# A fused attention and mixture-of-experts block: value tiles in the place of a missing projection tile, attended products in one block, four value buffers

## Chip, cores and metric

One core of one Trainium2 chip. The metric is the device time of one execution of the program in microseconds, median of several runs. Engines are named as the profile does: PE is TensorE, DVE VectorE, ACT ScalarE, POOL GpSimd, SP SyncE (which issues DMAs here).

## What is computed

Cross-attention with 16 heads over 32 batches of 100 queries and (by the causal mask) 100 keys, a residual, then a mixture of 16 experts with a shared expert over the 3200 rows, and a second residual. Cut to what matters:

```python
def attention(Q, K, V, WQ, WK, WV, Wfc, bfc):    # Q: 32 x 100 x 512, K = V: 32 x 722 x 512
    q, k, v = Q @ WQ.T, K @ WK.T, V @ WV.T       # each split into 16 heads of 32
    scores = einsum('bhqd,bhkd->bhqk', q, k) / sqrt(32)
    attn = softmax(where(tril, scores, -inf))
    y = einsum('bhqk,bhkd->bhqd', attn, v)
    return y @ Wfc.T + bfc
x = x + attention(layernorm(x), ctx_1024, ctx_1024, WQ, WK, WV, Wfc, bfc)
x = x + ffn(layernorm(x), gate_w, Wg, Wu, Wd, Ws_g, Ws_u, Ws_d)   # top-k experts, gelu(g) * u, shared expert
```

Matrix products are made in three passes of reduced-precision halves (hi x hi, hi x lo, lo x hi), so every product needs its operands split into a high half (a copy by ACT) and a low half (a subtraction on DVE or POOL).

## The kernel before

The program has two phases. `attention` writes the rows after attention, their norm and the router's logits to HBM; `feed_forward` begins when it has ended and is not touched by the change.

Attention runs in 35 steps, n = 0 to 34, each engine with its own list of work per step (`step(n)`, one function for each engine), tied together by semaphores. Step n makes the scores of batch n and finishes batch n - 1. On PE, in order: the scores of batch n (line 889, into bank A); the turns (transposes) of the normalised probabilities of batch n - 1 in four pieces of four heads (line 872, `p_turn`), two of them, into the two banks B; the output projection of a tile of 128 rows, if one is complete (`project`, into bank D); a first chunk of the keys or queries of the next group of four batches (`kq`, 12 matrix products of 400 columns, lines 81 to 83, into a bank B); the other two turns (into bank A); the router's logits of an older tile; the turn of a normed tile (line 899); the attended products of batch n - 1 for turned pieces 0 and 1 (line 926, `attend`), a second chunk, the attended products for pieces 2 and 3; last, a tile of values (`values`, 128 rows, into bank D as well).

A batch has 100 rows and a tile 128, so the two don't run in step: `o_tile(n)` gives the projection tile of step n (none in steps 0 to 2, 6, 11, 15, 20, 24, 29 and 34), `v_tile(n)` the value tile (none in steps 3, 8, 12, 17, 21, 26 and from 30 on). Chunks exist up to step 27. A value tile is copied to SBUF by ACT (`vt_copy`) and then placed by SP's DMAs, batch by batch, into the ring of VB value buffers (`place_values`, line 359), each piece once the ring's buffer has been read:

```python
for m, r0, r1, q0, q1 in pieces_of(tile):
    ge(sp, PV_full, m - VB + 1)
    sp.dma_start(v[m % VB][q0:q1, :], vt[tile % 2][r0:r1, :]).then_inc(v_in[tile % 2], 16)
```

The softmax of batch n goes through four engines: DVE adds mask and row scale to half the heads (line 714, `masks`), takes the peaks (line 725) and scales them (line 727, both in `peaks`); ACT takes the exponentials (line 597, four calls of four heads) and their sums; DVE inverts the sums (line 732, `invert`); POOL multiplies (line 481, `normalise`). DVE also copies the turned pieces to SBUF (line 736, `p_copy`), adds the residual (line 748) and makes the statistics of both norms (`ln1`, `ln2`). POOL also adds the bias to the rows of x (line 488, `add_bias`, which waits for SP's load of `xres`), makes the low halves of the context and of x (line 88) and the inverse roots (`rstd1`, `rstd2`). The attended rows go to SBUF as a high half (ACT, line 526) and a low half (DVE, line 88, yT_lo), and the next scores wait for the latter, as they write over the same bank.

Of the kernel before, what the change touches and what calls it, by code (L numbers as in the profile page):

```python
# [21 lines left out]
P = 128  # L22
# [3 lines left out]
KC = D // P  # L26
HC = P // DK
TOK = B * SQ
GB = 4
# [73 lines left out]
def attention(nc, t, handover):  # L103
    ctx = ExitStack()
    with ctx:
# [3 lines left out]
        def sem(name):  # L109
            return ctx.enter_context(nc.semaphore(name))  # L110

        CR, CX, YR, VB = 2 * GT, 96, 2 * P, 3
        w = {m: Halves(ctx, nc, "w" + m, [P, KC, D]) for m in "qvo"}
        w["k"] = handover.tokens
        xin = sb("xin", [P, KC, D])
# [205 lines left out]
        def _(sp):  # L321
# [59 lines left out]
                load_slice(GB + m, "x")  # L381
            load_x(GB)
            load_xres(0)

            def step(n):
                g, b = divmod(n, GB)
                tile, turned, routed = o_tile(n), o_tile(n - 1), o_tile(n - 2)
                if v_tile(n - 1) is not None:
                    place_values(v_tile(n - 1))
                if turned is not None:  # L390
                    sp.wait_ge(xn2_done, turned + 1)
                    sp.dma_start(t.xn2[ds(turned * P, P), :], xn2[:, :]).then_inc(xn2_out, 16)
                if has(n + GB + 1):
                    load_x(n + GB + 1)
                for m in ctx_steps(n):
                    if m + 2 < B:
                        load_slice(m + 2, "c")
                for m in x_steps(n):
                    if m + 2 < B:
                        load_slice(m + 2, "x")  # L400
                if tile is not None:
                    sp.wait_ge(x2_done, tile + 1)
                    sp.dma_start(t.x2[ds(tile * P, P), :], x2[:, tile % 2, :]).then_inc(x2_out[tile % 2], 16)
                    if tile + 1 < NT:
                        load_xres(tile + 1)
                if routed is not None:
                    store_logits(routed)
                if n == GB * (NG - 2) + 2:
                    sp.wait_ge(ctx_lo, B)
                    sp.wait_ge(xT_lo, B)  # L410
                    sp.dma_start(handover.unit, t.wgu[0, :, 0, :]).then_inc(handover.unit_in, 16)
                    sp.wait_ge(B_full, full("kq", NG - 1, KC - 1))
                    for i in range(2):
                        sp.wait_ge(x2T_out[i], 32 * (N0 // P // 2))
                    for dst, src in ((handover.tokens.hi, t.x2T_hi), (handover.tokens.lo, t.x2T_lo)):
                        sp.dma_start(dst[:, :, :].bitcast(f32), src[:, :, 0:N0]).then_inc(handover.tokens_in, 16)
                if turned is not None:
                    store_turned(turned)
                if n == B + 2:
                    store_logits(o_tile(n - 1))  # L420

# [10 lines left out]
        def _(pool):  # L432
# [69 lines left out]

            def step(n):
                tile = o_tile(n)
                if tile is not None:
                    add_bias(tile)
                if has(n - 1):
                    normalise(n - 1, 1)
                for m in ctx_steps(n):
                    ctx_low(m)  # L510
                for m in x_steps(n):
                    x_low(m)
                if tile is not None:
                    rstd2(tile)
                if has(n) and n % GB == GB - 1 and n < B - 1:
                    rstd1(n // GB + 1)
                if has(n):
                    normalise(n, 0)

            for n in range(B + 3):  # L520
                step(n)
# [2 lines left out]
        def _(act):  # L524
# [95 lines left out]
            def step(n):  # L620
                g, b = divmod(n, GB)
                now = chunks_of(n)
                turned, routed = o_tile(n - 1), o_tile(n - 2)
                for m in ctx_steps(n):
                    ctx_high(m)
                for m in x_steps(n):
                    x_high(m)
                if turned is not None:
                    scale_x2(turned)
                if has(n):  # L630
                    exponentials(n, 0)
                for i in now[0:1]:
                    kq_copy(g + 1, i)
                if routed is not None:
                    logits_in(routed)
                if has(n):
                    exponentials(n, 1)
                if turned is not None:
                    x2T_high(turned)
                if has(n):  # L640
                    exponentials(n, 2)
                for i in now[1:2]:
                    kq_copy(g + 1, i)
                if has(n - 1):
                    act.wait_ge(PV_full, n)
                    ge(act, O_full, last_tile(n - 1) - 1)
                    for cols, rows in ring_pieces(n - 1):
                        last = copy(yT.hi[:, :, cols], attended_rows()[:, :, rows])
                    last.then_inc(y_hi, 1)
                if has(n):  # L650
                    exponentials(n, 3)
                if v_tile(n) is not None:
                    vt_copy(v_tile(n))
                for i in now[2:]:
                    kq_copy(g + 1, i)
                if n == B + 2:
                    logits_in(turned)

# [4 lines left out]
        def _(dve):  # L663
# [93 lines left out]
            def step(n):  # L757
                tile, turned = o_tile(n), o_tile(n - 1)
                if has(n):
                    masks(n, 0)  # L760
                if has(n - 1):
                    invert(n - 1, 1)
                    ge(dve, PV_full, n - 1)
                    for c in (0, 1):
                        p_copy(n - 1, c)
                if has(n):
                    masks(n, 1)
                    peaks(n, 0)
                if has(n - 1) and not chunks_of(n):
                    p_copy(n - 1, 2)  # L770
                    p_copy(n - 1, 3)
                if has(n):
                    peaks(n, 1)
                if tile is not None:
                    residual(tile)
                    ln2(tile)
                if has(n - 1) and chunks_of(n):
                    p_copy(n - 1, 2)
                    p_copy(n - 1, 3)
                if has(n + GB):  # L780
                    ln1(n + GB)
                if turned is not None:
                    x2T_low(turned)
                if has(n):
                    invert(n, 0)
                if has(n - 1):
                    dve.wait_ge(y_hi, n)
                    for cols, rows in ring_pieces(n - 1):
                        last = low_part(nc.vector, yT.lo[:, :, cols], attended_rows()[:, :, rows], yT.hi[:, :, cols])
                    last.then_inc(y_lo, 1)  # L790

            for n in range(B + 3):
                step(n)
# [2 lines left out]
        def _(pe):  # L796
# [114 lines left out]
                                   k == 0, k == KC - 1)  # L911
                last.then_inc(LG_full, 1)

            def attend(m, chunks):

                if has(m + 1):
                    pe.wait_ge(masked, 2 * (m + 1) + 2)
# [1 line left out]
                    pe.wait_ge(y_lo, m)  # L919
                for tile in range(SQ * m // P, last_tile(m) + 1):  # L920
                    pe.wait_ge(v_in[tile % 2], v_count(tile))
                for c in chunks:
                    pe.wait_ge(p_done, p_count(m, c))
                    for j in range(HC):
                        q = slice(DK * j, DK * (j + 1))
                        last = nc.tensor.matmul(A[q, 0, c * SQ:(c + 1) * SQ],
                                                v[m % VB][:, c * P + DK * j:c * P + DK * (j + 1)],
                                                pT[:, c, j * SQ:(j + 1) * SQ],
                                                start=True, stop=True, tile_position=(0, DK * j))
                if KC - 1 in chunks:  # L930
                    last.then_inc(PV_full, 1)

            def project(n, tile):

# [7 lines left out]
                                   c == 0, c == KC - 1)  # L942
                last.then_inc(O_full, 1)

            def step(n):
                g, b = divmod(n, GB)
                now = chunks_of(n)
# [5 lines left out]
                    p_turn(n - 1, 1)  # L953
                if tile is not None:
                    project(n, tile)
                for i in now[0:1]:
                    kq(g + 1, i)
                if has(n - 1):
# [4 lines left out]
                if turned is not None:  # L963
                    x2_turn(turned)
                if has(n - 1):
                    attend(n - 1, (0, 1))
                for i in now[1:2]:
                    kq(g + 1, i)
                if has(n - 1):
                    attend(n - 1, (2, 3))  # L970
                if v_tile(n) is not None:
                    before = [k for k in range(NT) if last_batch(k) <= n - 2]
                    ge(pe, x2_done, len(before))
                    pe.wait_ge(vt_done, v_tile(n))
                    values(v_tile(n))
                for i in now[2:]:
                    kq(g + 1, i)
                if n == B + 2:
                    router(n, turned)

# [576 lines left out]
```

## Time and profile before

| | |
|---|---|
| median of 3 runs | 1774.02 us (1773.19 to 1776.74) |
| the profiled execution's own time | 1773.24 us |
| its span, first to last instruction | 1771.6 us |
| PE busy | 1691.5 us (95%) |
| DVE, ACT, POOL busy | 856.5 us (48%), 777.9 us (44%), 452.4 us (26%) |
| mean granted PE clock | 0.987 |
| first instructions of feed-forward | 512.19 us |

The profile is of one execution. Busy shares are over the whole span, so they say little on one phase: attention is its first 512 us. A wait names the engine whose semaphore came last. The granted clock is 1.00 at 2.4 GHz and 0.50 at 1.2 GHz. Positions such as 290.14 are microseconds from the span's start.

### The profile page before, as it was taken

How to read it: one execution, taken by the hardware profiler on the slowest of the kernel's cores; microseconds unless marked ns; L12 is line 12 of the kernel's file. 1: busy time of each engine (PE TensorE's matmuls, PEld its weight loads, DVE VectorE, ACT ScalarE, POOL GpSimd, SP SyncE). 2: the span in 40 equal slices, each digit the busy share in tenths (PEclk: the TensorE clock that was granted, in tenths of full speed). 3: DMA queues.
4: the chain of work that ended last, by engine and by line, in shares of the span. 5: the costliest groups of instructions: out<-in, count | busy, mean ns of one | idle time of the engine just before them, and what ended most of it. 6: DMA issues, size and time to landing. Idle time of an engine off the chain costs nothing.

```text
span 1771.6 us, 29599 instructions
## 1 busy us (share of the span) xinstructions
PE 1691.5 (95%) x10896; PEld 1535.2 (87%) x10896; DVE 856.5 (48%) x1383; ACT 777.9 (44%) x2064; POOL 452.4 (26%) x516
## 2 busy tenths in 40 slices
PE   7899998999779999999999999999999999999997
PEld 6787877878658999999999999999999999999996
DVE  5676666667733332221245545445454555545441
ACT  4766666666632211111134444444444444444441
POOL 3455445444350040000011212112222220121111
PEclk9999999999979999999999999999999999999999
DMA  6354344344362242221245555445555554555521
GB/s 213 81 150 125 101 144 129 106 131 155 97 204 76 78 74 72 72 71 59 83 146 172 146 157 159 147 149 158 155 149 157 155 150 143 158 154 160 154 42 18
DMA packets 143389, 223.82 MB, mean 126 GB/s; under 512 B 40522, under 2 KB 78398, under 8 KB 143294
## 3 DMA queue, kind: packets, MB, share of 16 engines
q1 hardware_dynamic: 126494, 183.93, 33.2%
q0 software_dynamic: 16800, 38.60, 9.8%
q8 instruction: 61, 1.00, 0.2%
q14 instruction: 34, 0.28, 0.0%
HBM read 170.32 MB, written 45.60 MB: 122 GB/s over the span
## 4 chain that ended last, share of the span: by engine, by line
PE 69%; DVE 1%; ACT 1%; issue 0%; POOL 0%
PE psG L81 8%; PE psG L83 8%; PE psG L82 8%; PE psU L83 8%; PE psU L81 8%; PE psU L82 8%; PE psY L81 7%; PE psY L82 7%; PE psY L83 7%; PE psY L1272 1%; DVE h_lo L88 0%; DVE hg L1457 0%; ACT h_hi L1318 0%; ACT hg L1344 0%; POOL out L1188 0%
## 5 line engine op out<-in xcount | busy, mean ns | idle before, releaser
L1344 ACT ACTIVATE hg<-psG 128x384 f32<-128x384 f32 (+1 forms) x192 | 95.3, 496 | 599.5 <-PE psU L83 599.5
L1457 DVE TENSOR_TENSOR hg<-psU,hg 128x384 f32<-128x384 f32 (+1 forms) x192 | 108.2, 563 | 457.9 <-ACT hg L1344 457.9
L81 PE MATMUL psY<-dn_hi,h_hi 128*128 128x512 f32 x584 | 229.7, 393 | 1.8 <-DVE h_lo L88 1.8
L597 ACT ACTIVATE probs<-probs,peak 100x100 f32<-100x100 f32 x512 | 185.9, 365 | 103.5 <-DVE peak L727 103.5
L83 PE MATMUL psY<-dn_hi,h_lo 128*128 128x512 f32 x584 | 230.7, 395 | 0.0
L82 PE MATMUL psY<-dn_lo,h_hi 128*128 128x512 f32 x584 | 230.2, 394 | 0.0
L1174 POOL DMA_INDIRECT xg<-after_attention_normed,idx_gather x48 | 48.0, 1000 | 549.9 <-PE psY L1272 535.6
L88 DVE TENSOR_TENSOR gu_lo<-gu_raw,gu_hi 128x1024 fp32r<-128x1024 f32 x135 | 165.5, 1226 | 46.1 <-ACT gu_hi L1318 46.1
L88 DVE TENSOR_TENSOR h_lo<-hg,h_hi 128x384 fp32r<-128x384 f32 (+1 forms) x192 | 108.3, 564 | 121.9 <-ACT h_hi L1318 121.9
L1318 ACT ACTIVATE h_hi<-hg 128x384 fp32r<-128x384 f32 (+1 forms) x192 | 101.7, 530 | 128.4 <-DVE hg L1457 128.4
L1318 ACT ACTIVATE gu_hi<-gu_raw 128x1024 fp32r<-128x1024 f32 x135 | 141.4, 1047 | 0.7 <-DMA gu_raw<-in_wgu 0.7
L81 PE MATMUL psG<-wk_then_tokens_hi,gu_hi 128*128 128x384 f32 (+1 forms) x384 | 133.4, 347 | 5.6 <-DVE gu_lo L88 5.6
L83 PE MATMUL psG<-wk_then_tokens_hi,gu_lo 128*128 128x384 f32 (+1 forms) x384 | 131.8, 343 | 0.0
L82 PE MATMUL psG<-wk_then_tokens_lo,gu_hi 128*128 128x384 f32 (+1 forms) x384 | 131.6, 343 | 0.0
L81 PE MATMUL psG<-xT_hi,gu_hi 128*128 128x384 f32 x384 | 130.7, 340 | 0.0
L83 PE MATMUL psU<-wk_then_tokens_hi,gu_lo 128*128 128x384 f32 (+1 forms) x384 | 130.2, 339 | 0.0
L82 PE MATMUL psU<-wk_then_tokens_lo,gu_hi 128*128 128x384 f32 (+1 forms) x384 | 130.2, 339 | 0.0
L81 PE MATMUL psU<-wk_then_tokens_hi,gu_hi 128*128 128x384 f32 (+1 forms) x384 | 130.1, 339 | 0.0
L81 PEld LDWEIGHTS psY<-dn_hi,h_hi 128*128 128x128 f32 x584 | 109.8, 188 | 23.3 <-DVE h_lo L88 2.7
L83 PEld LDWEIGHTS psY<-dn_hi,h_lo 128*128 128x128 f32 x584 | 109.6, 188 | 23.4
L83 PE MATMUL psG<-xT_hi,gu_lo 128*128 128x384 f32 x384 | 129.3, 337 | 0.0
L82 PE MATMUL psG<-xT_lo,gu_hi 128*128 128x384 f32 x384 | 128.9, 336 | 0.0
(173 smaller groups left out, 3854.3 us busy)
## 6 DMA issues: line engine op xcount, KB each, us to landing
gu_raw<-in_wgu SPq DMA_DIRECT2D x135, 512.0 KB, 4.3
dn_raw<-in_wdn SPq DMA_DIRECT2D x136, 256.0 KB, 3.3
xin<-in_x SPq DMA_DIRECT2D x32, 200.0 KB
xres<-in_x SPq DMA_DIRECT2D x25, 256.0 KB, 3.6
after_attention<-x SPq DMA_DIRECT2D x25, 256.0 KB, 3.1
after_attention_normed<-xn SPq DMA_DIRECT2D x25, 256.0 KB, 2.6
normed_turned_hi<-x2T_hi SPq DMA_DIRECT2D x25, 256.0 KB, 2.7
normed_turned_lo<-x2T_lo SPq DMA_DIRECT2D x25, 256.0 KB, 2.9
```

Of the source, the lines that this page charges most:

```text
L81: nc.tensor.matmul(out, lhs.hi[li], rhs.hi[ri], start=first, stop=False)
L82: nc.tensor.matmul(out, lhs.hi[li], rhs.lo[ri], start=False, stop=False)
L83: return nc.tensor.matmul(out, lhs.lo[li], rhs.hi[ri], start=False, stop=last)
L88: return eng.tensor_tensor(lo, whole, hi.bitcast(f32), ALU.subtract)
L597: last = nc.scalar.activation(scores, scores, ACT.Exp, bias=peak[:, m % 2, h:h + 1], scale=DK ** -0.5, accum_out=total[:, m % 2, h:h + 1])
L1174: pool.indirect_dma_start(xg[:, i, :], None, t.xn2, bass.IndirectOffsetOnAxis(ap=idx_gather[:, i:i + 1], axis=0))\
L1272: last = nc.tensor.transpose(X[:, k * P:(k + 1) * P], xg[:, i, k * P:(k + 1) * P], ident[:, :])
L1318: return nc.scalar.activation(out, in_, ACT.Copy)
L1344: nc.scalar.activation(hg[:, f % 2, 0:n], G[f % 2][:, 0:n], ACT.Gelu).then_inc(gelu_done, 1)
L1457: nc.vector.tensor_tensor(hg[:, f % 2, 0:n], U[f % 2][:, 0:n], hg[:, f % 2, 0:n], ALU.mult)\
```

## The change

A value tile, where there is no projection in its step, is made in the projection's place and copied by ACT behind the first chunk; otherwise it stays at the step's end. The attended products of all four pieces go in one block ahead of the second chunk. The ring has four value buffers. Around that, the orders of ACT, DVE and POOL within a step are rewritten. SP places a value tile at the end of its step instead of at the start of the next one, which gives the same sequence on its queue.

```diff
-        CR, CX, YR, VB = 2 * GT, 96, 2 * P, 3
+        CR, CX, YR, VB = 2 * GT, 96, 2 * P, 4
...
 @block.gpsimd step(n)
+                if has(n - 1):
+                    normalise(n - 1, 1)
                 if tile is not None:
                     add_bias(tile)
-                if has(n - 1):
-                    normalise(n - 1, 1)
...
+                if has(n):
+                    normalise(n, 0)
                 if tile is not None:
                     rstd2(tile)
                 if has(n) and n % GB == GB - 1 and n < B - 1:
                     rstd1(n // GB + 1)
-                if has(n):
-                    normalise(n, 0)
...
 @block.scalar step(n)
                     exponentials(n, 0)
+                    exponentials(n, 1)
                 for i in now[0:1]:
                     kq_copy(g + 1, i)
+                if o_tile(n) is None and v_tile(n) is not None:
+                    vt_copy(v_tile(n))
+                if has(n):
+                    exponentials(n, 2)
                 if routed is not None:
                     logits_in(routed)
-                if has(n):
-                    exponentials(n, 1)
                 if turned is not None:
                     x2T_high(turned)
-                if has(n):
-                    exponentials(n, 2)
-                for i in now[1:2]:
-                    kq_copy(g + 1, i)
                 if has(n - 1):
                     act.wait_ge(PV_full, n)
...
                     exponentials(n, 3)
-                if v_tile(n) is not None:
+                for i in now[1:]:
+                    kq_copy(g + 1, i)
+                if o_tile(n) is not None and v_tile(n) is not None:
                     vt_copy(v_tile(n))
-                for i in now[2:]:
-                    kq_copy(g + 1, i)
...
 @block.vector step(n)
                     invert(n - 1, 1)
+                if has(n):
+                    peaks(n, 0)
+                if has(n - 1):
                     ge(dve, PV_full, n - 1)
                     for c in (0, 1):
                         p_copy(n - 1, c)
                 if has(n):
                     masks(n, 1)
-                    peaks(n, 0)
-                if has(n - 1) and not chunks_of(n):
+                if has(n - 1) and not (chunks_of(n) and (tile is not None or v_tile(n) is not None)):
                     p_copy(n - 1, 2)
                     p_copy(n - 1, 3)
                 if has(n):
                     peaks(n, 1)
                 if tile is not None:
                     residual(tile)
-                    ln2(tile)
-                if has(n - 1) and chunks_of(n):
+                if has(n - 1) and chunks_of(n) and (tile is not None or v_tile(n) is not None):
                     p_copy(n - 1, 2)
                     p_copy(n - 1, 3)
-                if has(n + GB):
-                    ln1(n + GB)
-                if turned is not None:
-                    x2T_low(turned)
                 if has(n):
                     invert(n, 0)
+                if tile is not None:
+                    ln2(tile)
...
                     last.then_inc(y_lo, 1)
+                if turned is not None:
+                    x2T_low(turned)
+                if has(n + GB):
+                    ln1(n + GB)
...
 @block.tensor
-            def attend(m, chunks):
+            def attend(m):
...
-                for c in chunks:
+                for c in range(KC):
...
-                if KC - 1 in chunks:
-                    last.then_inc(PV_full, 1)
+                last.then_inc(PV_full, 1)
...
+            def values_of(n):
+                before = [k for k in range(NT) if last_batch(k) <= n - 2]
+                ge(pe, x2_done, len(before))
+                pe.wait_ge(vt_done, v_tile(n))
+                values(v_tile(n))
...
                 if tile is not None:
                     project(n, tile)
+                elif v_tile(n) is not None:
+                    values_of(n)
...
                 if has(n - 1):
-                    attend(n - 1, (0, 1))
-                for i in now[1:2]:
+                    attend(n - 1)
+                for i in now[1:]:
                     kq(g + 1, i)
-                if has(n - 1):
-                    attend(n - 1, (2, 3))
-                if v_tile(n) is not None:
...
-                    values(v_tile(n))
-                for i in now[2:]:
-                    kq(g + 1, i)
+                if tile is not None and v_tile(n) is not None:
+                    values_of(n)
```

DVE in step 17 (mask of half 0 to the second copies of the turned pieces), before:

```order
L714 SCALAR_TENSOR_TENSOR probs<-psA,mv,mask_sb 100x800
L732 RECIPROCAL total<-total 100x8
L736 COPY pT<-psB 100x400 x2
L714 SCALAR_TENSOR_TENSOR probs<-psA,mv,mask_sb 100x800
L725 TENSOR_REDUCE peak<-probs 100x8
L727 TENSOR_SCALAR peak<-peak 100x8
L725 TENSOR_REDUCE peak<-probs 100x8
L727 TENSOR_SCALAR peak<-peak 100x8
L748 TENSOR_TENSOR x<-psD,xres 128x512
L753 BN_STATS stats<-x 128x6
L755 BN_AGGR mv<-stats 128x2
L736 COPY pT<-psA 100x400 x2
```

and in the changed kernel:

```order
L714 SCALAR_TENSOR_TENSOR probs<-psA,mv,mask_sb 100x800
L732 RECIPROCAL total<-total 100x8
L725 TENSOR_REDUCE peak<-probs 100x8
L727 TENSOR_SCALAR peak<-peak 100x8
L736 COPY pT<-psB 100x400 x2
L714 SCALAR_TENSOR_TENSOR probs<-psA,mv,mask_sb 100x800
L725 TENSOR_REDUCE peak<-probs 100x8
L727 TENSOR_SCALAR peak<-peak 100x8
L748 TENSOR_TENSOR x<-psD,xres 128x512
L736 COPY pT<-psA 100x400 x2
L732 RECIPROCAL total<-total 100x8
L753 BN_STATS stats<-x 128x6
```

The peaks of half 0 (reduction and scaling) moved from behind the second mask to the place ahead of the first copies of turned pieces, and the inverting of half 0 ahead of the statistics of the second norm.

POOL in step 18 (probs<-probs,total is the normalising, xres<-xres,bias_sb the bias), from the end of step 17, before:

```order
L488 TENSOR_TENSOR xres<-xres,bias_sb 128x512
L481 TENSOR_TENSOR probs<-probs,total 100x800
L88 TENSOR_TENSOR cT_lo<-craw,cT_hi 128x4x100
L469 TENSOR_SCALAR mv<-mv 128x1
L471 TENSOR_TENSOR mv<-mv,half 128x1
L472 TENSOR_SCALAR offset<-mv 128x1
L475 TENSOR_TENSOR offset<-offset,mv 128x1
L481 TENSOR_TENSOR probs<-probs,total 100x800
```

and in the changed kernel:

```order
L482 TENSOR_TENSOR probs<-probs,total 100x800
L489 TENSOR_TENSOR xres<-xres,bias_sb 128x512
L88 TENSOR_TENSOR cT_lo<-craw,cT_hi 128x4x100
L482 TENSOR_TENSOR probs<-probs,total 100x800
L470 TENSOR_SCALAR mv<-mv 128x1
L472 TENSOR_TENSOR mv<-mv,half 128x1
L473 TENSOR_SCALAR offset<-mv 128x1
L476 TENSOR_TENSOR offset<-offset,mv 128x1
```

The normalising of half 1 stands ahead of the bias and the low half of the context, and that of half 0 ahead of the four instructions of the second norm, where it stood behind them.

## Rows read from the trace of the kernel before

**Rows 1.** The page, its first line: span and number of instructions.

```profile
span 1771.6 us, 29599 instructions
```

**Rows 2.** Windows: start:end, length, busy us of each engine, PEclk, DMA share, GB/s.

```profile
158.00:162.00 4.00, 4.00 (x16) 3.38 (x15) 3.97 (x8) 0.00 (x0) 0.00 (x0) 0.58 1.12 310
...
362.50:366.50 4.00, 4.00 (x28) 3.69 (x28) 1.84 (x5) 2.03 (x9) 3.04 (x5) 0.57 0.40 129
...
520.00:1760.30 1240.30, 1238.52 (x6548) 1150.80 (x6547) 523.32 (x775) 454.90 (x751) 206.83 (x224) 1.00 0.43 124
```

**Rows 3.** Waits of PE, 61 to 441.5 us: total us, times, longest us.

```profile
PE psA L872 <- POOL probs L481: 13.7, 6, 4.0
PE psA L889 <- DVE yT_lo L88: 10.0, 7, 2.3
PE psB L81 <- DVE pT L736: 5.8, 6, 1.0
```

**Rows 4.** Timeline of PE, steps 17 to 19: start us, us, what, idle before.

```profile
277.50 0.96 PE L889 MATMUL psA<-kT,qT 32*100 32x100 f32 x32
...
279.07 0.47 PE L81 MATMUL psD<-wo_hi,yT_hi 128*128 128x512 f32 x1
...
281.90 0.35 PE L81 MATMUL psB<-cT_hi,wk_then_tokens_hi 128*128 128x400 f32 x1
...
284.07 0.85 PE L872 MATMUL psA<-ident,probs 100*100 100x100 f32 x8
...
288.14 0.55 PE L926 MATMUL psA<-pT,v 100*32 100x100 f32 x16
...
290.14 0.96 PE L889 MATMUL psA<-kT,qT 32*100 32x100 f32 x32 [1.45 <-DVE yT_lo L88]
...
300.93 1.29 PE L872 MATMUL psA<-ident,probs 100*100 100x100 f32 x8 [4.02 <-POOL probs L481]
...
310.74 0.96 PE L889 MATMUL psA<-kT,qT 32*100 32x100 f32 x32
...
325.57 0.96 PE L889 MATMUL psA<-kT,qT 32*100 32x100 f32 x32
```

**Rows 5.** Timeline of POOL, steps 17 and 18.

```profile
279.77 1.52 POOL L481 TENSOR_TENSOR probs<-probs,total 100x800 f32<-100x800 f32 x1 [2.92 <-DVE total L732]
...
298.13 1.26 POOL L488 TENSOR_TENSOR xres<-xres,bias_sb 128x512 f32<-128x512 f32 x1 [8.01 <-DMA xres<-in_x]
...
299.35 1.52 POOL L481 TENSOR_TENSOR probs<-probs,total 100x800 f32<-100x800 f32 x1
```

**Rows 6.** SyncE's queue: one row of its waits, one of its timeline.

```profile
SPq L359 <- PE psA L926: 53.6, 6, 9.1
...
278.23 11.25 SPq L359 DMA_DIRECT2D v<-vt  x3
```

**Rows 7.** Timeline of PE, first and last steps.

```profile
48.59 0.89 PE L872 MATMUL psB<-ident,probs 100*100 100x100 f32 x8 [1.48 <-POOL probs L481]
...
475.19 1.57 PE L889 MATMUL psA<-kT,qT 32*100 32x100 f32 x32 [4.05 <-DVE yT_lo L88]
...
488.63 1.57 PE L872 MATMUL psB<-ident,probs 100*100 100x100 f32 x8 [5.37 <-POOL probs L481]
```

**Rows 8.** Timeline of POOL, step 31.

```profile
487.06 1.52 POOL L481 TENSOR_TENSOR probs<-probs,total 100x800 f32<-100x800 f32 x1
```

**Rows 9.** Timeline of DVE, steps 4 and 17.

```profile
92.45 2.54 DVE L727 TENSOR_SCALAR peak<-peak 100x8 f32<-100x8 f32 x1
...
278.53 1.05 DVE L714 SCALAR_TENSOR_TENSOR probs<-psA,mv,mask_sb 100x800 f32<-100x800 f32 x1 [2.56 <-PE psA L889]
...
281.49 0.98 DVE L725 TENSOR_REDUCE peak<-probs 100x8 f32<-100x800 f32 x1
...
282.50 0.85 DVE L727 TENSOR_SCALAR peak<-peak 100x8 f32<-100x8 f32 x1
```

**Rows 10.** Line 727: duration in ns min/median/max, first and last start.

```profile
L727 DVE TENSOR_SCALAR peak<-peak x64: 170/172/2544, 42.4 to 483.7; 100x8 f32<-100x8 f32 x64
```

More of the change, by code:

```diff
@@ L383, in _ @@
             load_xres(0)
+            place_values(0)
             def step(n):
@@ L387, in step @@
                 tile, turned, routed = o_tile(n), o_tile(n - 1), o_tile(n - 2)
-                if v_tile(n - 1) is not None:
-                    place_values(v_tile(n - 1))
                 if turned is not None:
@@ L418, in step @@
                     store_turned(turned)
+                if v_tile(n) is not None:
+                    place_values(v_tile(n))
                 if n == B + 2:
@@ L965, in step @@
                 if has(n - 1):
-                    attend(n - 1, (0, 1))
-                for i in now[1:2]:
+                    attend(n - 1)
+                for i in now[1:]:
                     kq(g + 1, i)
-                if has(n - 1):
-                    attend(n - 1, (2, 3))
-                if v_tile(n) is not None:
-                    before = [k for k in range(NT) if last_batch(k) <= n - 2]
-                    ge(pe, x2_done, len(before))
-                    pe.wait_ge(vt_done, v_tile(n))
-                    values(v_tile(n))
-                for i in now[2:]:
-                    kq(g + 1, i)
+                if tile is not None and v_tile(n) is not None:
+                    values_of(n)
                 if n == B + 2:
```

## The prediction

> **What bounds the kernel now.** I read the page first: 1771.6 us of span [rows 1], in which TensorE (PE) works almost throughout. The feed-forward phase is out of the question: from 520.0 to 1760.3 us PE is busy for 1238.5 of 1240.3 us [rows 2], and the diff does not touch it. What is won or lost in attention, before 512 us, shows in full in the time. So the view that matters is PE's waits in the attention steps. From 61 to 441.5 us they are three groups [rows 3]: 13.7 us before the second half of the probability turns (line 872, six times, released by POOL's normalising), 10.0 us before the scores (line 889, seven times, released by VectorE's low half of the attended rows), 5.8 us before a key/query chunk (line 81 into psB, six times, released by DVE's copy of the turned probabilities). PE loses more than it waits: after the longer stalls the granted clock reads 0.57 or 0.58 over 4 us [rows 2] (four such stretches; the rows show the first and the last), which is mostly the 1.2 GHz level. Each costs 4 x 0.43 = 1.7 us, 6.9 us together.
>
> The timeline says where the waits come from. Undisturbed, a step with everything in it (step 19, 310.74 to 325.57) takes 14.83 us; step 18 took 20.60 [rows 4]. In step 18, PE waited 4.02 us for POOL's normalising of batch 17 at 299.35; POOL had sat 8.01 us in the add of the bias ahead of it, waiting for xres to land [rows 5]. xres was late because SyncE stood in the placing of value tile 14 from 278.23 for 11.25 us, waiting for the attended products (53.6 us in six such places) [rows 6]: with three buffers, the third piece of a tile that spreads over three batches needs a buffer that the running step is still reading. The 5.8 us are the six steps without a projection: nothing stands between the turns and the chunk. Most of the 10.0 us are the six steps without a value tile: nothing stands between the second half of the attended products and the next scores. In step 17 that half began at 288.14 and the scores at 290.14, 1.45 us of it waiting [rows 4].
>
> **What the change removes.** All against the profiled execution's 1773.24 us, 0.78 under the median of the three runs.
> 1. Score waits, 10.0 us. Products and copies need the 2.0 us from 288.14 to 290.14 [rows 4]; now the second chunk lies between, 2.17 us by the first one's length (281.90 to 284.07). The products' second half no longer waits for that chunk, so from that half on PE has 0.55 us of products and a chunk in front of the scores, 2.7 us for a chain of 2.0: covered.
> 2. Turn waits, 13.7 us. The fourth buffer lets SyncE go on at once, so xres lands early, and normalising now precedes the bias. Either alone is enough.
> 3. Chunk waits, 5.8 us. A value tile in the projection's place covers the DVE copies as the projection (279.07 to 281.90, 2.83 us) does elsewhere.
> 4. The slow-clock stretches behind the stalls, 6.9 us.
> 5. Each of these 18 waits also costs the pipeline's refill: step 18's excess of 20.60 - 14.83 = 5.77 us is 4.02 + 1.7 and hardly more, but the chunk-wait steps run some 0.2 us past their wait. I take 0.2 x 18 = 3 us (0 to 4).
> 6. Ends. In step 1 PE waited 1.48 us for the first normalising [rows 7]; with exponentials 0 and 1 ahead of the chunk copy that shortens, and value tile 2 covers the copies: 2 us (0 to 3). In the last steps PE waited 5.37 us at 488.63 for the normalising at 487.06, which stood in POOL's order behind the second norm's root [rows 7, 8]. Now it comes first, and inverting comes before the norm on DVE. Counted through, it starts 9 us after its scores (475.19), not 11.9: 3 us, and about 1 of slow clock behind it; against that, step 28 has no chunk to cover the later second mask: -0.7. I take 3 (0 to 5).
>
> Sum of gains: 10.0 + 13.7 + 5.8 + 6.9 + 3 + 2 + 3 = 44 us (36 to 48).
>
> **What it adds.** The peak of half 0 moves ahead of the copies. That starts the exponentials 2.5 us earlier but brings a hazard. Count in step 17 from its scores at 277.50: DVE's mask begins at 1.03 [rows 9], its inverting follows, and this releases POOL's normalising, from 2.27 to 3.79 (279.77, 1.52 us) [rows 5]. The reduction, now next on DVE, begins some 0.15 us before the normalising and takes 1.0 (281.49 to 282.50), so the small scaling of the peak (line 727) starts at 3.12, inside the normalising, in every step. This instruction has a median of 172 ns and a maximum of 2544 [rows 10]; the long ones are those that begin while POOL works: at 282.50 it took 0.85 us, until POOL's instruction ended, and at 92.45 it took 2.54, over three POOL instructions one behind the other [rows 9]. Of the 64, 16 lasted 0.56 us or more; where another POOL instruction was ready at the boundary, I count 11 entries and 5 misses.
> The price: if the scaling gets in at the first boundary, it ends at 3.85, the first copy at 4.3, and the chunk at 4.40 (281.90) hardly waits. If it misses, it runs on behind the bias add (1.26 us [rows 5]) to 5.1, and the chunk starts at 5.7: 1.28 us in each of 20 projection steps, about 0.9 in the six others: 0 to 31 us. I take 5 in 16, 10 us.
> The Trainium skill ("SBUF — State Buffer", section "Who interferes with whom") says that VectorE in a two-port mode, which this scaling can enter, and GpSimd hold a shared port pair by an exclusive lock, whoever issues first for the whole instruction. The rows agree on the blocking, not on its length: 2.54 us spans three instructions. By the rule of one instruction this term would be nothing and the forecast about 1737.
> Next, the turned copies of chunks 2 and 3 on DVE now must be done before one block of products instead of around a chunk. With the peak of half 1 held up by POOL's low halves of x in ten projection steps, the copies end, counted on with the same durations, at 8.9 to 9.9, against products that PE could begin 1.2 to 2 us behind the second turns (284.07, so 6.57): 0 to 1.4 us each, 2 to 12 us in all; I take 6, about the middle, as both outcomes of the same lock are in the trace.
> Last, the norm statistics of the next batch are now DVE's last work, and the group's inverse root on POOL comes behind them; at steps 3, 11 and 15, which become short, the next mask waits about 0.7 us: 2 us (0 to 3). The value copies, and SyncE's order, which stays the same, cost nothing: ScalarE copies a value tile while PE works on scores and turns, as before; only if ScalarE fell behind by PE's next chunk, 2.2 us, would it show.
>
> Sum of costs: 10 + 6 + 2 = 18 us (2 to 46). Net: -26. 1773.2 - 26 = 1747.
>
> **Rivals.**
> (a) The scaling nearly always gets in at the first boundary. For: 11 of 16 do. Costs fall to about 4 us: -40, 1733.
> (b) It nearly always misses. The one boundary in the trace with normalising in front and work behind is the start of the long case at 92.45, a miss; steps repeat the same timing, so they may all go alike. Costs about 35: -9, 1764.
> (c) Slower. It misses two boundaries each time, as at 92.45, and ends behind one POOL instruction more, about 1 us later by the 2.54 us over three: 2.3 us before each of 26 chunks, 60 us against 44 of gain: +16, 1789. It decides from 1.7 us a step on. Against: one case in sixteen rode that far.
> (d) The change doesn't do what it says: SyncE stays late for another reason, or ScalarE's new place for the logits copy delays the attended copy, so that turn and score waits come back (24 us plus slow clock): no change, 1773. Against: in step 19 no queue is late, and the wait named at line 359 is the buffer's.
>
> **How the numbers follow.** Forecast (some boundaries missed) 0.55, (a) 0.20, (b) 0.13, (c) 0.06, (d) 0.06. A measurement can tell about 0.2%, 3.5 us. Forecast, (a) and (b) are faster: 0.88; (d) is the same: 0.06; (c) slower: 0.06. The range takes in the forecast's bounds, most of (a) and (b): 1731 to 1764; left out are (c), (d) and the tails.
>
> **What would show it.** Right: PE's waits before line 889 and before the second turns are gone between 61 and 430 us; line 359 waits for attended products no longer; the clock stays at 1.00 to the last steps; a step like 18 takes about 15 us. The lock: line 727's median rises from 172 ns to about 0.75 us; new PE waits before psB on DVE's copies appear, some 10 us in all. None of them means (a); in each step 1.2 us means (b); 2.3 us means (c). The prediction is wrong if those waits remain, or if attention's end moves by under 10 or over 45 us.

## The result: slower, and the profile after

The changed kernel takes 1793.67 us (median of 4 runs, 1790.33 to 1796.25) against 1773.61 us before (four runs, one more than in the table above): ratio 1.0106, 95% interval 1.0088 to 1.0125. The profiled execution took 1790.33 us, 17.1 more than that of before.

The waits of before are gone. This is the view of PE's waits in steps 2 to 27 of the changed kernel, to be held against [rows 3], with SyncE's row of line 359 against [rows 6]:

```profile
PE psB L81 <- DVE pT L736: 42.1, 20, 4.1
```

```profile
SPq L359 <- PE psA L929: 0.3, 1, 0.3
```

No wait before the scores, none before the turns, SyncE's 53.6 us down to 0.3. In their place stands one wait, before a key/query chunk on DVE's copies of the turned probabilities: 20 times, 42.1 us, where before it was 5.8. The same stretch as windows (start:end, length, busy time of each engine, PEclk, DMA share, GB/s) with one of its slow stretches:

```profile
59.10:457.20 398.10, 355.63 (x3480) 306.70 (x3480) 298.53 (x480) 248.78 (x1046) 183.92 (x214) 0.96 0.41 119
...
219.50:225.50 6.00, 5.81 (x24) 5.66 (x25) 3.95 (x8) 4.04 (x22) 0.53 (x1) 0.50 0.64 176
```

Steps 2 to 27 took 398.1 us; before, from 61.16 to 441.49, 380.3. The granted clock fell to 0.50 behind seven of these waits, so its mean here is 0.96: 4% of 398 us, some 16 us more. DVE's busy time rose from 252.7 to 298.5 us with the same instructions: a held instruction counts as busy. Which one it is shows in the duration of line 727 (ns, min/median/max), against [rows 10]:

```profile
L727 DVE TENSOR_SCALAR peak<-peak x64: 170/556/4574, 41.4 to 502.7; 100x8 f32<-100x8 f32 x64
```

Step 4, which has low halves of x to make, in the timelines of DVE, POOL and PE:

```profile
85.75 0.19 DVE L732 RECIPROCAL total<-total 100x8 f32<-100x8 f32 x1
85.87 0.99 DVE L725 TENSOR_REDUCE peak<-probs 100x8 f32<-100x800 f32 x1
86.89 3.87 DVE L727 TENSOR_SCALAR peak<-peak 100x8 f32<-100x8 f32 x1
90.67 1.04 DVE L736 COPY pT<-psB 100x400 f32<-100x400 f32 x2
```

```profile
86.02 1.52 POOL L482 TENSOR_TENSOR probs<-probs,total 100x800 f32<-100x800 f32 x1 [1.37 <-DVE total L732]
87.50 1.26 POOL L489 TENSOR_TENSOR xres<-xres,bias_sb 128x512 f32<-128x512 f32 x1
88.72 1.03 POOL L88 TENSOR_TENSOR cT_lo<-craw,cT_hi 128x400 fp32r<-128x400 f32 x1
89.70 2.02 POOL L88 TENSOR_TENSOR xT_lo<-craw,xT_hi 128x400 fp32r<-128x400 f32 x2
```

```profile
91.38 0.42 PE L81 MATMUL psB<-cT_hi,wk_then_tokens_hi 128*128 128x400 f32 x1 [3.98 <-DVE pT L736]
```

The scaling begins 0.87 us after POOL's normalising, as forecast, but does not come through at 87.5. It ends at 90.76, at the boundary between the two low halves of x: four POOL instructions have passed. The copies start behind it, and the chunk waits 3.98 us. Step 6 has no bias and no low half of x; there the run behind the normalising is one instruction, and the scaling comes through ahead of it:

```profile
124.70 0.68 DVE L727 TENSOR_SCALAR peak<-peak 100x8 f32<-100x8 f32 x1
125.30 1.04 DVE L736 COPY pT<-psB 100x400 f32<-100x400 f32 x2
```

```profile
123.83 1.52 POOL L482 TENSOR_TENSOR probs<-probs,total 100x800 f32<-100x800 f32 x1 [5.20 <-DVE total L732]
125.31 1.05 POOL L88 TENSOR_TENSOR cT_lo<-craw,cT_hi 128x400 fp32r<-128x400 f32 x1
```

### The profile page after: what moved, and what is told of

The parts are those of the page before. It is cut to its first block, busy times and chain, and to the rows that moved or that the text cites. A ratio compares the mean times of both kernels' runs of the same rounds, so it can differ in the third digit from the quotient of the medians.

```text
span 1788.8 us, 29542 instructions
## 1 busy us (share of the span) xinstructions
PE 1695.6 (95%) x10896; PEld 1542.6 (86%) x10896; DVE 903.5 (51%) x1383; ACT 781.8 (44%) x2064; POOL 451.4 (25%) x516
## 4 chain that ended last, share of the span: by engine, by line
PE 69%; DVE 1%; ACT 1%; issue 0%; POOL 0%
PE psG L81 8%; PE psG L83 8%; PE psG L82 8%; PE psU L83 8%; PE psU L81 8%; PE psU L82 8%; PE psY L81 7%; PE psY L82 7%; PE psY L83 7%; PE psY L1275 1%; DVE h_lo L88 0%; DVE hg L1460 0%; ACT h_hi L1321 0%; ACT hg L1347 0%; POOL out L1191 0%
## 5 line engine op out<-in xcount | busy, mean ns | idle before, releaser
L482 POOL TENSOR_TENSOR probs<-probs,total 100x800 f32<-100x800 f32 x64 | 97.5, 1524 | 236.3 <-DVE total L732 236.3
```

The lines of the kernel that those rows point to most:

```text
L482: pool.tensor_tensor(scores, scores, total[:, m % 2, heads].unsqueeze(2).broadcast_to([SQ, HH, SQ]), ALU.mult).then_inc(normed, 1)
```

## Experiments

Theory L: the scaling is held for as long as POOL works without a pause, and DVE's copies and PE's chunk stand behind it. Rival R: the new orders are late by themselves, and the long scaling only shows it.

**Scaling on ACT.** On the changed kernel:

```diff
-                nc.vector.tensor_scalar(top, top, -DK ** -0.5, None, ALU.mult).then_inc(shift_done, 1)
...
+                    act.wait_ge(peaked, 2 * m + e // 2 + 1)
+                    top = peak[:, m % 2, e * HC:(e + 2) * HC]
+                    nc.scalar.activation(top, top, ACT.Copy, scale=-DK ** -0.5).then_inc(shift_done, 1)
                     act.wait_ge(shift_done, 2 * m + e // 2 + 1)
```

> The changed kernel, with the scaling of the peaks (line 727) taken from DVE and done by ACT in front of the exponentials; nothing else. Theory L (the scaling is held for as long as POOL works without a pause, and DVE's copies and PE's chunk queue behind it): the waits of PE before psB on the copies, 42.1 us in the changed kernel, fall under 8 us, the steps with low halves of x lose their 3 to 4 us, and the time is 1735 us (1728 to 1746). Rival R (the new orders are late by themselves, since the peaks now stand ahead of the copies, and the long scaling only shows it): the psB waits keep at least 30 us, 1780 us or more.

Measured: 1732.31 us, ratio 0.9752 (0.9732 to 0.9773). PE's waits from 64 to 400 us are one row, and steps 2 to 27 a window of 337.66 us at full clock:

```profile
PE psB L81 <- DVE pT L737: 0.8, 2, 0.4
```

```profile
63.15:400.81 337.66, 336.59 (x3478) 295.73 (x3477) 233.76 (x429) 256.18 (x1099) 185.03 (x214) 1.00 0.48 141
```

One kind of instruction, 64 times 0.17 us where nothing holds it, cost some 61 us where it stood (1793.67 to 1732.31). R falls: the orders are good.

**Peaks of half 0 back behind the second mask**, the scaling on DVE:

```diff
-                if has(n):
-                    peaks(n, 0)
                 if has(n - 1):
                     ge(dve, PV_full, n - 1)
...
                     masks(n, 1)
+                    peaks(n, 0)
```

> The changed kernel with one part undone: the peaks of half 0 stand behind the second mask again, as before; the scaling stays on DVE. L: the scaling still falls into POOL's work and is still long (median above 0.8 us), but the first copies are ahead of it, so the psB waits go (under 8 us), while the exponentials and the second copies come late: 1750 to 1768 us. R, if it is the peaks' place alone: the same fall, but with the scaling short (median 0.17 us). If the loss is in the value tiles' place or in the one block of products: 1785 us or more.

Measured: 1761.70 us, ratio 0.9926 (0.9909 to 0.9942). The scaling is still held, up to 2.78 us, but the chunk doesn't wait; the second copies and the attended rows do (PE's waits, 64 to 400 us):

```profile
PE psA L928 <- DVE pT L736: 11.2, 9, 2.3
PE psA L891 <- DVE yT_lo L88: 6.0, 9, 1.2
```

The median of line 727 was 0.171 us, not above 0.8: only 20 of the 64 were long. Time and place came out as L has it. The median is the one that R named, so this run alone does not part the two; the run before it does, where the peaks keep their new place and the waits go all the same.

**Four value buffers alone**, on the kernel before:

```diff
-        CR, CX, YR, VB = 2 * GT, 96, 2 * P, 3
+        CR, CX, YR, VB = 2 * GT, 96, 2 * P, 4
```

> The kernel before with four value buffers and nothing else. If SyncE's 53.6 us behind line 359 are what makes xres late: PE's turn waits fall from 13.7 us to under 3, the slow-clock stretches behind them go, and the time is 1752 us (1747 to 1757). If SyncE is held by the next thing in its order instead, xres stays late: 1768 us or more.

Measured: 1755.59 us, ratio 0.9885 (0.9868 to 0.9901). The turn waits of [rows 3] are gone, the other two stay at 7.8 us (five times, from 64 to 400 us) and 5.8.

**POOL's low halves of x behind the normalising of half 0**, on the changed kernel:

```diff
-                for m in x_steps(n):
-                    x_low(m)
                 if has(n):
                     normalise(n, 0)
+                for m in x_steps(n):
+                    x_low(m)
```

> The changed kernel with POOL's low halves of x (one or two per step, in half of the steps) moved behind the normalising of half 0, so that POOL's run behind the normalising of half 1 is shorter by two instructions. L: in those steps the scaling falls from 3.9 to 1.9 us, as in the steps without them, the psB waits from 42 to about 26 us, the clock recovers, and the time is 1770 us (1763 to 1778). If which boundary it gets in at is chance: the long ones change by no rule, 1785 to 1797 us.

Measured: 1763.37 us, ratio 0.9932 (0.9906 to 0.9958). The psB wait is 20.5 us (14 times, at most 2.1), and line 727 reaches 2.91 us at most. With a shorter run the hold is shorter: the hold follows the length of POOL's run. The gain was at the good end of what was expected.

**No scaling at all**, on the changed kernel: the factor goes into the inverse root (`(var + EPS) * DK`, then the power), the peak is reduced with its sign turned.

```diff
-                pool.tensor_scalar(var, var, EPS, None, ALU.add)
+                pool.tensor_scalar(var, var, EPS, float(DK), ALU.add, ALU.mult)
...
-                                                scale=DK ** -0.5, accum_out
+                                                scale=1.0, accum_out
...
-                nc.vector.tensor_reduce(top, scores, AX.X, ALU.max).then_inc(peaked, 1)
-                dve.wait_ge(peaked, 2 * m + h + 1)
-                nc.vector.tensor_scalar(top, top, -DK ** -0.5, None, ALU.mult).then_inc(shift_done, 1)
+                nc.vector.tensor_reduce(top, scores, AX.X, ALU.max, negate=True).then_inc(shift_done, 1)
```

> The changed kernel without any scaling of the peaks: the factor goes into the inverse root that POOL makes anyway (one more operand in an instruction that is there), the peak is reduced with its sign turned, the exponential has the factor 1. L: as with the scaling on ACT, a little better since ACT has 64 instructions less: 1730 us (1725 to 1735), no psB waits over 2 us in sum. R: 1780 us or more.

Measured: 1730.58 us, ratio 0.9740 (0.9724 to 0.9756); PE has no wait at all between 64 and 400 us. It beats both kernels, and differs by less than the runs' spread from the scaling on ACT.

**Scaling on ACT in the kernel before**, the edit of the first experiment on the older text:

```diff
-                nc.vector.tensor_scalar(top, top, -DK ** -0.5, None, ALU.mult).then_inc(shift_done, 1)
...
+                    nc.scalar.activation(top, top, ACT.Copy, scale=-DK ** -0.5).then_inc(shift_done, 1)
```

> The kernel before, with the scaling of the peaks on ACT and nothing else. L says that the long scalings (16 of 64) lie off PE's path there, behind the copies: 1773 us (1769 to 1777). If the scaling on ACT is a gain by itself, whatever the order, it shows here as well: 1760 us or less.

Measured: 1777.19 us, against 1775.09 for the kernel before in the same session: ratio 1.0010 (1.0000 to 1.0021). It is 0.2 us over the range, in a session whose kernel before stood 1.5 us higher as well. The edit is worth nothing where little waits behind the scaling.

**Normalising ahead of the bias alone**, on the kernel before, three buffers:

```diff
-                if tile is not None:
-                    add_bias(tile)
                 if has(n - 1):
                     normalise(n - 1, 1)
+                if tile is not None:
+                    add_bias(tile)
```

> The kernel before, with POOL's normalising of half 1 ahead of the bias and nothing else; three value buffers. My working said that either this or the fourth buffer is enough for the turn waits. If so: turn waits under 3 us and 1752 us (1747 to 1757). Against: xres still lands late, so the residual on DVE is late and with it the second copies that stand behind it; part of the wait comes back before the attended products: 1757 to 1765 us.

Measured: 1767.38 us, ratio 0.9946 (0.9929 to 0.9964), a smaller gain than either range had. The turn waits are gone, but SyncE's row stands as before, and the score waits grew from 7.8 us to 11.5 (PE's from 64 to 400 us; SyncE's whole):

```profile
PE psA L889 <- DVE yT_lo L88: 11.5, 5, 2.8
PE psB L81 <- DVE pT L736: 5.8, 6, 1.0
PE psA L926 <- DVE pT L736: 0.4, 1, 0.4
```

```profile
SPq L359 <- PE psA L926: 54.2, 6, 9.7
```

Before the attended products only 0.4 us came back, so what I named against was not it; the score wait came back longer instead. The trace shows why, and it is the held scaling again. In the step before each of these five score waits the bias now stands in POOL's run behind the normalising, and the scaling of half 0 under that run took 1.09 to 2.77 us, where it took 0.17 to 1.53 in the same steps of the kernel before. In step 17 it was 2.10 us for the 0.85 of [rows 9]:

```profile
281.55 2.10 DVE L727 TENSOR_SCALAR peak<-peak 100x8 f32<-100x8 f32 x1
```

There the low half of the attended rows began 13.25 us after the step's scores instead of 12.01, and the next scores waited 2.68 us instead of 1.45. The slow clock stayed, too: at four of these waits it stood at 0.50 for 17 us together, against some 14 in the same steps of the kernel before.

**Scaling on ACT, three value buffers**, on the changed kernel; beside the first experiment's edit:

```diff
-        CR, CX, YR, VB = 2 * GT, 96, 2 * P, 4
+        CR, CX, YR, VB = 2 * GT, 96, 2 * P, 3
```

> The changed kernel with the scaling on ACT, and three value buffers in place of four. If the fourth buffer is still needed once the normalising goes first, SyncE waits 50 us behind line 359 again, xres lands late, and residual and second copies hold the attended products by 1 to 2 us in six steps: 1741 us (1736 to 1750). If the new orders make it idle: 1732 us (1729 to 1735).

Measured: 1734.46 us, ratio 0.9776 (0.9759 to 0.9794). SyncE waits again, 42.4 us behind line 359, and PE hardly sees it (0.9 us before the products). The buffer that is worth 20 us in the old orders is worth some 2 in the new, which is within the spread of the runs.

**Scaling on ACT, attended products in two blocks around the second chunk**, with ACT's copy of that chunk ahead of the attended rows again:

```diff
-                    attend(n - 1)
+                    attend(n - 1, (0, 1))
                 for i in now[1:]:
                     kq(g + 1, i)
+                if has(n - 1):
+                    attend(n - 1, (2, 3))
```

> The changed kernel with the scaling on ACT, and the attended products in two blocks around the second chunk again (ACT copies that chunk ahead of the attended rows, as before). If the one block is what removed the score waits: they come back in the six steps without a value tile, and now in the six without a projection too, as their value tile no longer stands at the end: 12 times about 1.4 us, 1748 us (1741 to 1754). If the earlier exponentials removed them: 1732 us (1729 to 1736).

Measured: 1753.21 us, ratio 0.9876 (0.9859 to 0.9892), 21 us above the scaling on ACT. The score waits are back, 14.3 us in 11 places between 64 and 400 us:

```profile
PE psA L893 <- DVE yT_lo L88: 14.3, 11, 1.4
PE psB L81 <- DVE pT L737: 2.7, 3, 1.1
```

**Scaling on ACT, every value tile at the end of its step**, in PE's order and ACT's:

```diff
-                elif v_tile(n) is not None:
-                    values_of(n)
...
-                if tile is not None and v_tile(n) is not None:
+                if v_tile(n) is not None:
                     values_of(n)
```

> The changed kernel with the scaling on ACT, and every value tile at the end of its step again. The copies of the turned pieces end about 3.8 us after the scores, the turns at 1.6, so the first chunk waits 2 us in the six steps without a projection: 1745 us (1740 to 1750). If that place is worth nothing: 1732 us (1729 to 1736).

Measured: 1749.66 us, ratio 0.9853 (0.9836 to 0.9869), 17 us above it. PE waits before psB six times, 11.5 us.

**Scaling on DVE as a product of two tensors**, on the changed kernel:

```diff
-                nc.vector.tensor_scalar(top, top, -DK ** -0.5, None, ALU.mult)
+                nc.vector.tensor_tensor(top, top, minus[0:SQ, :], ALU.mult)
```

> The changed kernel with the scaling on DVE at the same place, but as a product of two tensors in SBUF instead of a tensor with a constant. If it is the kind of instruction (a second read of SBUF beside POOL's, by the rule on two SBUF inputs) that is held, this one is held as long: psB waits about 40 us, 1792 us (1785 to 1798). If only the form with one input and a constant is held: 0.2 us each and 1733 us (1728 to 1740).

Measured: 1791.35 us, ratio 1.0087 (1.0070 to 1.0104). It is held just as long (ns, min/median/max):

```profile
L730 DVE TENSOR_TENSOR peak<-peak,minus x64: 166/556/4573, 41.9 to 506.9; 100x8 f32<-100x8 f32 x64
```

Here `minus` is a tensor in SBUF that POOL fills with the factor once, ahead of the steps. The Trainium skill ("SBUF — State Buffer", section "Who interferes with whom") says that a VectorE instruction with two inputs in SBUF contends with a GpSimd instruction that reads SBUF, as one in a two-port mode does. This run agrees.

## Why the prediction was wrong, by its steps

**The gains** were right in kind and close in size. Items 1 to 5 made 39.4 us for steps 2 to 27. With the scaling out of the way these steps took 337.7 us in place of 380.3: 42.7. The parts overlap, though. Undone singly from there, the one block is worth 21 us, the value tiles' place 17 and the buffer 2; done singly in the old kernel, the buffer is worth 20.

**"Either alone is enough"** (item 2) was wrong in the kernel before: the buffer alone gave 20 us, the normalising first alone 8. Both remove the turn waits; with three buffers the score waits then grew, as the bias behind the normalising holds the scaling longer, and the slow clock stayed with them.

**The ends** (item 6): step 1 gave its 2.0 us (step 2 starts at 59.14 for 61.16), but not reliably: in the runs with the scaling on ACT and without it, which keep these orders, step 2 starts at 63.15 and 63.79, behind a stretch of slow clock at 51.7 and 50.5. The last steps gave nothing: from the scores of step 28 to the first product of feed-forward 74.8 us (457.18 to 532.00) for 73.2 (441.49 to 514.65), where I had taken 3 off. The normalising of the last batch did come earlier, its turns 12.1 us behind its scores (493.19 to 505.29) for 13.4 [rows 7], but the three steps ahead took 36.0 us (457.18 to 493.19) for 33.7. PE waited 8.9 us for 6.9 in them, before the second turns and the scores. The waits for the second masks are much the same (2.6 for 2.4); but the value tile of step 29 has moved away from the step's end, and the scores of step 30 wait 3.25 us where they didn't wait before.

**The second copies** (6 us) and **the norm statistics** (2 us): no wait before the attended products is left in the changed kernel, so 0 for the first; for the second, 0.8 us of psB wait in the run with the scaling on ACT, in the steps behind 11 and 15.

**The step that failed is the price of the held scaling:** "I take 5 in 16, 10 us." It is 42.1 us of waits, some 16 of slow clock behind them and 2 to 3 more: 60.4 us between the changed kernel's steps 2 to 27 (398.1) and those with the scaling on ACT (337.7). Place, collision and timing were right, the chance at a boundary was not a chance. I counted entries and misses over all boundaries of the old trace as if each were drawn anew. Sorted by what follows, the same sixteen say something else: nine of the eleven entries lie at the boundary ahead of the last instruction of POOL's run (those at 42.45 and 90.43 came earlier), and four of the five misses at earlier boundaries (that at 53.02 came at the last, as did one at 43.94 that the count of five leaves out). In eight of the thirteen long cases with more work to come, just one instruction was to come. The new order puts the scaling under the first instruction of a run of three to six in 20 of the 26 steps, and in all 20 it missed the first boundary.

So the term's upper bound, 31 us, was too low as well: it let the scaling miss one boundary in each step. It missed none in six steps, one in ten, two in two, three in seven and four in one. Rival (c), to which I gave 0.06 because I had counted cases in which runs were short, comes nearest. Its mechanism is right in kind, as the scaling rides over several instructions, but not its two misses in every step; and that its 60 us and 1789 lie so near is partly luck, as it put all of them down to waits, where 42 are waits and most of the rest is slow clock.

## What to carry to other kernels

Where two engines exclude each other, look at the whole unbroken run of the one that holds, not at the instruction that happens to run: moving a short instruction of 0.17 us under the first of five cost 3.9 us here. Before a frequency from a trace is carried into a new order, ask whether its cases differ in something that the new order changes. And when a bundle of edits loses, find its one bad part before dropping it: here the rest of it was a gain of 43 us (1775.59 to 1732.31 in one session).

## What the hardware showed that was not expected

DVE's scaling is not released at the next boundary of POOL's instructions, but mostly at the one ahead of the last instruction of POOL's unbroken run: 0.68 us behind normalising with one more to come, 1.92 with two, 3.9 with four. In steps 2 to 27 of the changed kernel 25 of the 26 scalings of half 0 follow this; one (281.12 us, 1.90) came through earlier in its run, as did the one of step 1 (50.17 us, 0.84). With the low halves of x moved, three came through only at the run's end (2.9 us). The Trainium skill's page named above gives one whole instruction, of whoever issued first, as the length of the hold. Here the measurement decides: the longest hold, 4.57 us, spans five POOL instructions, and four of them began after the scaling had. Whether the rule is one of POOL's queue or of the port no run tells.

At or behind seven of the twenty psB waits (1.9 to 4.1 us long) the granted clock fell to 0.50 for 3 to 7 us; behind others of 3.0 us it did not. It cost the changed kernel some 16 us, more than a third of the waits' own 42.
